# Second attention's projections in three one-pass terms, and VectorE's queue reordered in the long attentions of a decoder

## The edit

In l1a the queries, keys and values are projected with high and low parts, in three one-pass terms; for queries and keys the weights stay the stationary operand and the 128 tokens stream past. The high and low weights take over the buffers of l0a's, and GpSimd makes them at the end of l0f (those of l1x at the end of l1a). VectorE makes the low part of x in l1a. In l1x the queries are projected in float32 from a float32 copy of x, so the low part of x is no longer made; the small sum of squares and epsilon moves from GpSimd to VectorE. VectorE's queue is reordered: the product with the cosines follows the normalisation of the output rows, and the squares' sums stay ahead of it. In l1a and l1x VectorE, not ScalarE, copies the turned output rows.

```diff
--- before.py
+++ after.py
@@ -145,11 +145,13 @@
         split = isinstance(w_in, tuple)
         rotated = rope is not None or batch_rope is not None
         late = batch_rope is not None
+        x_split = split and not late
+        turn_by_dve = qkv_bias is None
         by_position = mask is not None and keep is None
         norm = Norm(ctx, nc, name, sem)
         xn = sb("xn", [P, 2, D])
-        xn_t = sb("xn_t", [P, 2, KC, S], F32R if split else F32)
-        if split:
+        xn_t = sb("xn_t", [P, 2, KC, S], F32R if x_split else F32)
+        if x_split:
             xn_low = sb("xn_low", [P, 2, KC, S], F32R)
             xn_low_done = sem("xn_low_done")
         if ctx_t is not None:
@@ -248,40 +251,38 @@
             def project_qk(b, par):
                 pe.wait_ge(xn_t_done, b + 1)
                 waits(pe, qk_t_done if not rotated else squared if late else qk_done, b)
-                if split:
+                if x_split and rotated:
                     w_high, w_low = w_in
-                    width = 2 * D if ctx_t is None else D
                     for n, (left, right) in enumerate(((xn_t, w_high), (xn_t, w_low), (xn_low, w_high))):
                         if n == 2:
                             pe.wait_ge(xn_low_done, b + 1)
                         for c in range(KC):
-                            last = pe.matmul(qk_bank[:, 0:width], left[:, par, c, :],
-                                             right[:, c, 0:width],
+                            last = pe.matmul(qk_bank[:], left[:, par, c, :], right[:, c, 0:2 * D],
                                              start=n == c == 0, stop=n == 2 and c == KC - 1)
-                    if ctx_t is not None:
-                        pe.wait_ge(c_high_done, b + 1)
-                        for n, (left, right) in enumerate(((c_high, w_high), (c_high, w_low),
-                                                           (c_low, w_high))):
-                            if n == 2:
-                                pe.wait_ge(c_low_done, b + 1)
+                elif late and split:
+                    w_high, w_low, w_q = w_in
+                    for c in range(KC):
+                        pe.matmul(qk_bank[:, 0:D], xn_t[:, par, c, :], w_q[:, c, 0:D],
+                                  start=c == 0, stop=c == KC - 1)
+                    pe.wait_ge(c_high_done, b + 1)
+                    for n, (left, right) in enumerate(((c_high, w_high), (c_high, w_low),
+                                                       (c_low, w_high))):
+                        if n == 2:
+                            pe.wait_ge(c_low_done, b + 1)
+                        for c in range(KC):
+                            last = pe.matmul(qk_bank[:, D:2 * D], left[:, par, c, :],
+                                             right[:, c, D:2 * D],
+                                             start=n == c == 0, stop=n == 2 and c == KC - 1)
+                else:
+                    pe.wait_ge(xn_low_done, b + 1)
+                    w_high, w_low = w_in
+                    for f in range(2 * KC):
+                        for n, (left, right) in enumerate(((w_high, xn_t), (w_low, xn_t),
+                                                           (w_high, xn_low))):
                             for c in range(KC):
-                                last = pe.matmul(qk_bank[:, D:2 * D], left[:, par, c, :],
-                                                 right[:, c, D:2 * D],
+                                last = pe.matmul(qk_bank[:, f * S:(f + 1) * S],
+                                                 left[:, c, f * P:(f + 1) * P], right[:, par, c, :],
                                                  start=n == c == 0, stop=n == 2 and c == KC - 1)
-                elif rotated:
-                    for c in range(KC):
-                        pe.matmul(qk_bank[:, 0:D], xn_t[:, par, c, :], w_in[:, c, 0:D],
-                                  start=c == 0, stop=c == KC - 1)
-                    pe.wait_ge(c_loaded[par], 8 * (b - par) + 16)
-                    for c in range(KC):
-                        last = pe.matmul(qk_bank[:, D:2 * D], c_t[:, par, c, :], w_in[:, c, D:2 * D],
-                                         start=c == 0, stop=c == KC - 1)
-                else:
-                    for f in range(2 * KC):
-                        for c in range(KC):
-                            last = pe.matmul(qk_bank[:, f * S:(f + 1) * S],
-                                             w_in[:, c, f * P:(f + 1) * P], xn_t[:, par, c, :],
-                                             start=c == 0, stop=c == KC - 1)
                 last.then_inc(qk_p_done, 1)
 
             def project_v(b, par):
...
@@ -459,6 +456,15 @@
                 dve.tensor_tensor(probs_t[:, g, :, :], probs_t[:, g, :, :],
                                   keep[:, None, :].broadcast_to([P, 4, S]), ALU.min
                                   ).then_inc(zeroed, 1)
+
+            def by_cosines(b, tab):
+                dve.wait_ge(qk_done, b + 1)
+                waits(dve, rot_done, b)
+                cos = tab[:, 0:2 * HD].rearrange("p (a d) -> p a d", a=2)
+                dve.tensor_tensor(by_cos[:].rearrange("p (a h d) -> p a h d", a=2, h=H),
+                                  qk[:].rearrange("p (a h d) -> p a h d", a=2, h=H),
+                                  cos[:, :, None, :].broadcast_to([P, 2, H, HD]),
+                                  ALU.mult).then_inc(cos_done, 1)
 
             def body(t, phase, live):
                 par, xp = phase % 2, (phase - XN) % 2
@@ -494,33 +500,20 @@
                 if live(SC):
                     head_max(t - SC, HG - 1)
                     max_parts(t - SC)
-                if live(XN) and split and late:
-                    b = t - XN
-                    dve.wait_ge(xn_t_done, b + 1)
-                    waits(dve, v_p_done, b - 1)
-                    dve.tensor_tensor(xn_low[:, xp, :, :].rearrange("p c t -> p (c t)"), xn_tp,
-                                      xn_t[:, xp, :, :].rearrange("p c t -> p (c t)").bitcast(F32),
-                                      ALU.subtract).then_inc(xn_low_done, 1)
-                if live(PR) and rotated:
+                if live(PR) and rotated and not late:
                     b = t - PR
-                    if not late:
-                        dve.wait_ge(qk_p_done, b + 1)
-                        waits(dve, sin_done, b)
-                        dve.tensor_tensor(qk[:], qk_bank[:], qkv_bias[:, 0:2 * D],
-                                          ALU.add).then_inc(qk_done, 1)
-                    tab = rope if not late else seq(batch_rope, b)
-                    dve.wait_ge(qk_done, b + 1)
-                    waits(dve, rot_done, b)
-                    cos = tab[:, 0:2 * HD].rearrange("p (a d) -> p a d", a=2)
-                    dve.tensor_tensor(by_cos[:].rearrange("p (a h d) -> p a h d", a=2, h=H),
-                                      qk[:].rearrange("p (a h d) -> p a h d", a=2, h=H),
-                                      cos[:, :, None, :].broadcast_to([P, 2, H, HD]),
-                                      ALU.mult).then_inc(cos_done, 1)
-                    if late:
-                        dve.wait_ge(squared, b + 1)
-                        waits(dve, rms_done, b)
-                        dve.tensor_reduce(sum_sq[:], squares[:].rearrange("p (h d) -> p h d", d=HD),
-                                          axis=AX.X, op=ALU.add).then_inc(summed, 1)
+                    dve.wait_ge(qk_p_done, b + 1)
+                    waits(dve, sin_done, b)
+                    dve.tensor_tensor(qk[:], qk_bank[:], qkv_bias[:, 0:2 * D],
+                                      ALU.add).then_inc(qk_done, 1)
+                if live(PR) and late:
+                    b = t - PR
+                    dve.wait_ge(squared, b + 1)
+                    waits(dve, rms_done, b)
+                    dve.tensor_reduce(sum_sq[:], squares[:].rearrange("p (h d) -> p h d", d=HD),
+                                      axis=AX.X, op=ALU.add).then_inc(summed, 1)
+                    dve.wait_ge(summed, b + 1)
+                    dve.tensor_tensor(mean_sq[:], sum_sq[:], k.rms_eps[:], ALU.add).then_inc(rms_eps, 1)
                 if live(PV):
                     b = t - PV
                     dve.wait_ge(o_rows_done, b + 1)
@@ -530,7 +523,11 @@
                     dve.tensor_tensor(o_n[:].rearrange("p (h d) -> p h d", d=HD), o_rows[:, :, 0:HD],
                                       share[:, :, None].broadcast_to([P, H, HD]), ALU.mult
                                       ).then_inc(o_n_done, 1)
-                if live(XN) and split and not late:
+                if live(PR) and rotated and not late:
+                    by_cosines(t - PR, rope)
+                if live(PR) and late:
+                    by_cosines(t - PR, seq(batch_rope, t - PR))
+                if live(XN) and x_split:
                     b = t - XN
```

(38 more changed lines are left out.)

## What the kernel has to compute

```python
# x = x + f(layernorm(x)) for each part, in the order L0 attention, L0 cross attention,
# L0 experts, L1 attention, L1 cross attention, L1 feed-forward
def _L1_attn_ref(x, W_qkv, W_out):              # 16 heads of 16, window of 64
    qkv = (x @ W_qkv).reshape(B, S, 3, N_HEADS, D_HEAD).transpose(2, 0, 3, 1, 4)
    q, k, v = qkv[0], qkv[1], qkv[2]
    scores = einsum('bhsd,bhtd->bhst', q, k) * SCALE + window_mask
    out = einsum('bhst,bhtd->bhsd', softmax(scores), v)
    return out.transpose(0, 2, 1, 3).reshape(B, S, D_MODEL) @ W_out

def _L1_xattn_ref(tgt, src, tgt_pos, src_pos, Wq, Wkv, Wo, q_norm_w, k_norm_w):
    q, (k, v) = heads(tgt @ Wq), heads(src @ Wkv)
    q, k = rms_norm(q, q_norm_w), rms_norm(k, k_norm_w)
    q, k = rope(q, tgt_pos), rope(k, src_pos)
    return heads_to_rows(softmax(q @ k.T / hd ** 0.5) @ v) @ Wo
```

## Where the time went without the edit

| | |
|---|---|
| time, median of 3 (lowest, highest) | 1605.45 us (1604.16, 1607.5) |
| profiled execution, its own time and span | 1607.56 us, 1605.7 us |
| busy: TensorE, its weight loads, VectorE, ScalarE, GpSimd | 84%, 65%, 76%, 45%, 40% |
| first items of l0a, l1a, l1x turned at | 31.0, 739.0, 1065.7 us |
| TensorE busy from 900 to 940 us (in l1a) | 38.34 of 40 us |
| TensorE, VectorE, GpSimd busy from 1240 to 1300 us (in l1x) | 52.54, 50.12, 51.43 of 60 us |

### Profiler output for the unedited kernel

How to read it: one execution, slowest core, us unless ns; L and a number is a source line. 1 busy time by engine, 2 the same in 40 slices (tenths; PEclk the granted TensorE clock), 3 DMA queues, 4 the chain that set the end, 5 groups by cost and what they waited for, 6 DMA issues and landing times. The chain is left out here.

```text
span 1605.7 us, 45602 instructions
## 1 busy us (share of the span) xinstructions
PE 1344.8 (84%) x16073; PEld 1051.4 (65%) x16078; DVE 1214.2 (76%) x3021; ACT 716.7 (45%) x1718; POOL 644.9 (40%) x914
## 2 busy tenths in 40 slices
PE   1899999969997999996999999958888888812756
PEld 1677777749995777775777777737777777611323
DVE  4688888736776888885777777747888888576986
ACT  0455555533331111112555555525666666533843
POOL 2577777641112101021000000038888889433026
PEclk9999999979998999998999999958999999955977
DMA  8000000001110000000000000000000000010002
GB/s 284 2 1 0 0 0 0 3 11 31 32 33 1 1 0 0 0 0 1 2 0 0 0 0 1 2 14 15 14 13 13 14 16 11 2 54 0 1 14 92
DMA packets 31921, 27.19 MB, mean 17 GB/s; under 512 B 3032, under 2 KB 30048, under 8 KB 31584
## 3 DMA queue, kind: packets, MB, share of 16 engines
q1 hardware_dynamic: 30528, 25.64, 4.9%
q10 hardware_dynamic: 1312, 0.48, 0.1%
HBM read 21.92 MB, written 4.19 MB: 16 GB/s over the span
## 5 line engine op out<-in xcount | busy, mean ns | idle before, releaser
L698 POOL TENSOR_TENSOR l1x_rms<-l1x_sum_sq,minus_half 128x32 f32<-128x32 f32 x32 | 175.3, 5477 | 2.5
L1025 DVE SCALAR_TENSOR_TENSOR x_all<-l0f_pair,l0f_weight,x_all 128x256 f32 (+1 forms) x256 | 123.3, 482 | 34.2 <-PE l0f_pair L991 27.1
L459 DVE TENSOR_TENSOR l1a_probs_t<-l1a_probs_t,tables 128x512 f32<-128x512 f32 x128 | 85.2, 688 | 51.7 <-ACT l1a_probs_t L586 49.4
L122 POOL TENSOR_TENSOR l1a_var_eps<-l1a_mean_var,eps 128x1 f32<-128x1 f32 x32 | 6.1, 190 | 262.2 <-DVE l1a_mean_var L116 262.2
L688 POOL TENSOR_SCALAR_AFFINE_SELECT l0a_probs_t<-l0a_probs_t 128x512 f32<-128x512 f32 x128 | 95.2, 744 | 0.0
L444 DVE TENSOR_REDUCE l1x_neg_max<-l1x_scores 128x4 f32<-128x512 f32 x128 | 82.2, 684 | 10.2 <-PE l1x_scores L326 9.2
L991 PE MATMUL l0f_pair<-L_experts_high,l0f_xn_high 128*128 128x512 f32 x256 | 89.7, 432 | 0.0
L679 POOL TENSOR_TENSOR l0a_by_sin<-l0a_qk,tables 128x256 f32<-128x256 f32 x64 | 58.2, 929 | 76.8 <-DVE l0a_qk L509 76.8
L444 DVE TENSOR_REDUCE l0a_neg_max<-l0a_scores 128x4 f32<-128x512 f32 x128 | 79.5, 683 | 11.8 <-PE l0a_scores L338 10.3
L122 POOL TENSOR_TENSOR l0f_var_eps<-l0f_mean_var,eps 128x1 f32<-128x1 f32 x32 | 6.1, 189 | 199.1 <-DVE l0f_mean_var L116 199.1
L444 DVE TENSOR_REDUCE l1a_neg_max<-l1a_scores 128x4 f32<-128x512 f32 x128 | 79.5, 683 | 7.9 <-PE l1a_scores L338 7.7
(11 more groups left out here) (346 smaller groups left out, 4011.4 us busy)
## 6 DMA issues: line engine op xcount, KB each, us to landing
l0x_c_t<-in_ctx_t SPq DMA_DIRECT2D x32, 128.0 KB, 2.1
l1x_c_t<-in_ctx_t SPq DMA_DIRECT2D x32, 128.0 KB, 2.1
out<-x_all SPq DMA_DIRECT2D x8, 512.0 KB, 2.9
x_all<-in_x SPq DMA_DIRECT2D x1, 3584.0 KB, 13.2
L_experts_sb<-in_L_experts SPq DMA_DIRECT2D x1, 2048.0 KB, 12.1
L_attn_w_in_sb<-in_L_attn_w_in SPq DMA_DIRECT2D x2, 768.0 KB, 9.5
L_xattn_w_in_sb<-in_L_xattn_w_in SPq DMA_DIRECT2D x2, 768.0 KB, 14.7
l1f_down_raw<-in_w_down SPq DMA_DIRECT2D x1, 704.0 KB, 6.7
```

Of the source, the lines that this page charges most:

```text
L122: pool.tensor_tensor(n.var_eps[:, par, :], n.mean_var[:, par, 1:2], k.eps[:, 0:1], ALU.add).then_inc(n.eps_added, 1)
L459: dve.tensor_tensor(probs_t[:, g, :, :], probs_t[:, g, :, :], keep[:, None, :].broadcast_to([P, 4, S]), ALU.min).then_inc(zeroed, 1)
L698: pool.tensor_tensor(rms[:], sum_sq[:], k.minus_half[:, 0:2 * H], ALU.pow).then_inc(rms_done, 1)
L1025: dve.scalar_tensor_tensor(seq(x, b), pair_banks[e // 2][:, e % 2 * D:(e % 2 + 1) * D], weight[:, par, e:e + 1], seq(x, b), ALU.mult, ALU. ...
```

## A guess before measuring

The prediction took TensorE to bound the second attention. A 24 us loss there, less gains of 16 us in the last attention and 3 us in the first, made about 5 us slower: 1611 us, range 1582 to 1634.

## Timing with the edit

The kernel now needs 0.62% more time.

The changed kernel takes 1614.01 us (median of 5) beside 1605.11 us for the kernel before. The ratio taken from all executions, not from the two medians, is 1.0062 with a 95% interval of 1.0042 to 1.0081: slower by 0.6%. The profiled execution took 1614.98 us, its span 1613.2 us, with a mean clock of 0.938 (before 0.935).

The account below looks back on a forecast made before the run.

Parts of the forecast that it names:

- the new query and key product costs more than the rest gains: Second attention: 24 one-pass records cost 2.76 us against 1.78, plus 0.98 us an item; other changes give back about 0.25.
- 24 us for the second attention: Loss forecast for the second attention: 0.98 us an item, less about 0.25 given back, over some 33 items.
- VectorE's two new operations in that stage: Second attention: making the low part of x and copying the output rows would fit beside the longer projection.
- 0.5 us an item, 16 us, in the last attention: Last attention: 0.5 us gained of 0.87 us of TensorE's waits an item, 33 times, 16 us in all.
- the count of the waits: Last attention: two TensorE waits an item, 0.37 us for the low part of x, which goes, 0.5 for normalised rows.
- the first attention: First attention: the 0.28 us wait goes, but the exponentials end almost as late; 0.1 us gained, 3 us in all.

## Looking back

### Why the prediction was right, and where it was wrong

**Right: the new query and key product costs more than the rest gains.** The prediction held that 24 one-pass records of 128 columns (a record is one matmul in the trace) would run at the pace of their weight loads, 0.115 us, and not in half the time of records with 256 columns, 0.06 us. They run at 0.113 us, against 0.111 for each of the 16 float32 records they replace: a record with one pass gained nothing, and eight records more cost 0.92 us a product (2.71 us in place of 1.79). This is the main cause of the slower kernel: with only this product put back to float32 the kernel took 0.9921 of the time before (interval 0.9905 to 0.9938), with it 1.0062 (1.0042 to 1.0081), 1.4% or some 23 us apart. That columns do not set the pace showed when each record was cut into two of 64 columns: at the full clock they too took 0.113 us each. That issuing a record does not set it shows in the scores of the changed kernel, whose 32 records, each with a load of 32 rows, took 0.029 us apiece. What is left is the load of 128 rows by 128 columns that each record brings, or another cost that a record over all 128 rows has whatever its columns; no run parts these two. At half the clock a record took 0.215 us, with 64 columns or 128. The Trainium skill, "TensorE: Matmul & The Clock Gate", section "LDWEIGHTS (loading the stationary operand)", puts a load of 128 columns at 128/1.2, 107 ns; the trace agrees within 6% at the full clock, and not at half the clock, where the measurement decides. Its section "Back-to-back issue gap" gives about 81 ns for matmuls of 128 columns in a stream of loads and matmuls, by which the 24 would take 1.9 us, an estimate; the trace shows 2.71 us to the next operation, so here the measurement decides.

**Mis-sized in its parts: 24 us for the second attention, measured 20.6.** The prediction took 0.73 us for each of 33 items. A steady item, timed from start to start of its normalisation on VectorE, grew by only 0.42 us, from 9.42 to 9.84. Averaged over the items from 830 to 990 us, the product's 0.92 us is offset by a shorter way from the product that takes off the maxima to the next scores (2.66 us in place of 2.93), by an earlier turn of the maxima (0.12 us) and by about 0.1 us in other places. Of the shorter way 0.07 us is the value projection, and 0.12 us lies between the output projection and the scores, where TensorE waited for ScalarE's exponentials before. That VectorE took over ScalarE's copy explains this last part: with the copy's move alone, the old projection kept, that stretch fell from 1.36 to 1.08 us. What the prediction left out is the start of the stage: with the new product TensorE's granted clock stood at 0.50 (1.2 GHz) until about 755 us, 18 us after the first product began; with the float32 product it was back at 1.00 (2.4 GHz) at about 746 us before the change, 5 us after the first product, and at about 742 us with the product alone put back. Every run with the new product stayed low beyond 753 us, every run with the float32 product had returned by 748 us. One stretch of both kernels, before and then changed (busy us of TensorE, its loads, VectorE, ScalarE, GpSimd, then granted clock), TensorE busy throughout in both:

```profile
748.00:752.00 4.00, 4.00 (x56) 3.50 (x60) 0.00 (x0) 1.20 (x5) 0.00 (x0) 1.00 0.01 4
```

```profile
748.00:752.00 4.00, 4.00 (x20) 4.00 (x19) 0.00 (x0) 0.00 (x0) 0.02 (x1) 0.50 0.00 0
```

The first six items start over 38.9 us in place of 31.4: 7.5 us of the 20.6. Two errors, a steady cost too high and a start forgotten, met near the forecast: that 24 lies so close to 20.6 is luck.

**Right: VectorE's two new operations in that stage cost nothing.** With them kept and only TensorE's product put back, an item took 9.34 us, less than before the change, and VectorE still waited about 1.1 us an item for TensorE ahead of the copy. But the copy's move alone, with the old projection, left the item at 9.42 us: then TensorE's turn of the maxima waits for VectorE, and VectorE's stretch from the addition to the maxima is as long as TensorE's.

**Wrong: 0.5 us an item, 16 us, in the last attention.** Measured were 0.08 us an item (9.80 to 9.72) and 9.1 us from the stage's start to the end, nearly half of it, 4.1 us, after the last item's normalisation. The step that failed is the count of the waits: the wait of TensorE for the low part of x (0.37 us an item) went, and a new one took its place. In one item of four, from the 6th to the 22nd of the 32, GpSimd's product with the sines now started just ahead of the two small operations on VectorE that write the parts of the maxima; these then took 0.71 and 0.64 us in place of 0.17 each, and TensorE waited up to 1.4 us. When GpSimd's product was made to wait for the two small operations, with nothing else changed, the item fell to 9.38 us, which gives 0.42 of the 0.5 us, and the ratio to the kernel before fell to 1.0020 (1.0006 to 1.0033). The Trainium skill, "SBUF — State Buffer", section "Who interferes with whom", says that only the port pair shared by VectorE and GpSimd contends, and that it is an exclusive lock; the trace fits it: each small operation lasted about as long as one of GpSimd's two products, 0.72 us on average.

It was not the move of the cosines that put them there, as the parts stand ahead of the cosines in VectorE's queue in both kernels: with the copy of the output rows given back to ScalarE and the cosines left in their new place, the parts took 0.17 us in every steady item. Without that copy between ScalarE's exponentials TensorE waits less for them, and its query and key product, and with it GpSimd's sines, come sooner against VectorE's list: in the item concerned the sines start 4.1 us after the item's normalisation on VectorE, with the copy given back 4.6 us and in the kernel before 4.4 us, the parts at 4.13 us in all three. The move of the cosines itself relieved both engines: before, they stood beside the sines and took 0.92 to 1.15 us, after it 0.68, and the sines 721 ns in place of 941 on average. A second cost sits in the copy's new place: TensorE's output projection starts 1.06 us after the start of the value projection in place of 0.79, as it waits for VectorE's copy.

**Right in size: the first attention.** Forecast 3 us, measured 3.0 us from its first item to the next part's, and 1.3 to 3.7 us in the traces of the six other runs, all of which keep this part of the change. A steady item fell by 0.07 us where 0.1 was forecast; TensorE's wait of 0.28 us an item for the normalised rows is gone.

**The sum.** Forecast +5 us with a time of 1611 us; measured +0.62% (0.42 to 0.81%), 9 to 10 us, inside the range of 1582 to 1634. By the traces it is 7.5 us: the last attention fell 7 us short of its gain, and the second lost 3 us less than forecast; these two errors offset each other in part. What remains open is why the clock returns later with the new product, and how much of the last attention's end is the clock's: before the change it stood at 0.50 from 1388 to 1394 us, 13 us ahead of the stage's last product, and in every other trace it is at 1.00 there, down to the last 3 us, but no run changes that alone.

### What to carry to other kernels

Before trading a float32 product for three one-pass products, count the records and their weight loads, not the passes: where each load serves 128 columns, a one-pass record cost as much as a float32 record (0.113 and 0.111 us); in the value projection, with 256 columns a load, the three terms reached the next operation after 0.80 us in place of 0.87. And when an engine is relieved of work, look at what it now releases sooner, and beside what that will run: with ScalarE's copy moved to VectorE, GpSimd's product started early enough, in one item of four, to hold two tiny operations on the path for 1.0 us together. One more wait on GpSimd took 0.34 us off the mean item.

### What the hardware showed that was not expected

- With records of 64 columns back to back the granted clock fell from 1.00 to 0.50, with TensorE busy for 1.30 of 1.30 us ahead of the fall and 4.30 of 4.30 us behind it, and came back before the next item's product; a record took 0.113 us at the one and 0.215 us at the other.
- At the start of the second attention the same was seen from the other side: from 748 to 752 us TensorE was busy for 4.00 of 4 us, with one-pass records of 128 and then 256 columns, and ran at 0.50 throughout. At that clock a record took 0.215 us with either width.
- An operation on 128x16 elements took 0.71 us instead of 0.17 beside one GpSimd product, and one on 128x512 elements 0.92 to 1.15 us instead of 0.68.
